# The column group innermost in the first convolution's result and in the taps' matmuls

### What is the reference?

```python
y = relu(batchnorm(einsum('oc,bchw->bohw', conv1_w, x) + conv1_b))   # 64 -> 16 channels
wdyn = einsum('ok,bkhw->bohw', conv2_w, y) + conv2_b                 # 9 taps for each pixel
patches = unfold(x)                                                  # 3x3, zero padded
out = einsum('bckhw,bkhw->bchw', patches, wdyn)                      # x is (8, 64, 64, 64)
```

### What was edited?

The result of the convolution is written to PSUM with the column group `a` innermost, and `y16` keeps that order. The filters' matmuls read `y16` and write PSUM with the same order, so that three-column steps skip groups of four elements. The mask multiplication reads PSUM in the old order, through a rearranged view, and writes `filt` as before.

```diff
             def filters(im, hh, r):
                 b = bank_a.full(dve, im, "filters", hh, r)
-                dve.tensor_tensor(filt[hh].rearrange("p (g r w) -> p g r w", r=PR, w=W)[:, :, r, :],
-                                  psum[0:PK, b, :].rearrange("p (g w) -> p g w", w=W),
-                                  bandmask[:, :].unsqueeze(1).to_broadcast([PK, RG, W]), ALU.mult).then_inc(freed[b], 1)
+                dve.tensor_tensor(filt[hh].rearrange("p (g r a w) -> p g r a w", r=PR, a=WP, w=PW)[:, :, r, :, :],
+                                  psum[0:PK, b, :].rearrange("p (g w a) -> p g a w", a=WP, w=PW),
+                                  bandmask[:, :].rearrange("p (a w) -> p a w", w=PW).unsqueeze(1)
+                                  .to_broadcast([PK, RG, WP, PW]), ALU.mult).then_inc(freed[b], 1)
...
                 b = bank_a.claim(pe, im, "conv", c)
                 pe.matmul(psum[0:Y_HI_ROWS, b, :], bias_rows[:, B_CONV:B_CONV + Y_HI_ROWS], ones3[:, :], start=True,
                           stop=False)
-                pe.matmul(psum[0:Y_HI_ROWS, b, :], conv_w[:, :], xpad[:, 1 + TPC * c:1 + TPC * c + TPC, 1:W + 1],
+                pe.matmul(psum[0:Y_HI_ROWS, b, :].rearrange("p (t w a) -> p t a w", a=WP, w=PW), conv_w[:, :],
+                          xpad[:, 1 + TPC * c:1 + TPC * c + TPC, 1:W + 1].rearrange("p t (a w) -> p t a w", a=WP),
                           start=False, stop=True).then_inc(filled[b], 1)
...
-                y = y16[:, :].rearrange("p (g r a w) -> p g r a w", r=PR, a=WP, w=PW)[:, :, r, :, :]
-                o = psum[0:PK, b, :].rearrange("p (g a w) -> p g a w", a=WP, w=PW)
+                y = y16[:, :].rearrange("p (g r w a) -> p g r w a", r=PR, a=WP, w=PW)[:, :, r, :, :]
+                o = psum[0:PK, b, :].rearrange("p (g w a) -> p g w a", a=WP, w=PW)
                 for k in range(3):
-                    mm = pe.matmul(o[:, :, :, k::3], tap_w[:, hh, r, k, :, :].rearrange("p i j -> p (i j)"),
-                                   y[:, :, :, k::3], start=True, stop=True)
+                    mm = pe.matmul(o[:, :, k::3, :], tap_w[:, hh, r, k, :, :].rearrange("p i j -> p (i j)"),
+                                   y[:, :, k::3, :], start=True, stop=True)
                 mm.then_inc(filled[b], 1)
```

### Where does the old version spend its time?

One profiled execution on the slowest core, in us unless ns is written; L12 is line 12 of the kernel. 1 busy time (PEld: TensorE's weight loads), 2 busy tenths in 40 slices (PEclk: granted clock), 3 DMA queues, 4 the chain that ended last, 5 costly groups with the idle time before them and its releaser, 6 DMA issues.

```text
span 766.1 us, 16903 instructions
## 1 busy us (share of the span) xinstructions
PE 664.9 (87%) x6201; PEld 470.7 (61%) x6201; DVE 610.6 (80%) x1486; ACT 539.1 (70%) x921; POOL 445.2 (58%) x650
## 2 busy tenths in 40 slices
PE   2868774987499999999999999999999878988887
PEld 0555753675367776767676667667766756564534
DVE  7766857898899898999898989998999878784311
ACT  1122332785488888798979897989798878889852
POOL 0066239827981899188927893689358952723300
PEclk9888767998699999999999999999999999999999
DMA  5251019000500052005200430043000300030123
GB/s 86 67 81 36 3 42 126 1 2 1 79 2 9 16 92 57 9 16 86 63 9 16 72 77 8 16 72 76 2 21 18 78 2 21 18 75 22 44 68 69
DMA packets 60982, 31.68 MB, mean 41 GB/s; under 512 B 42660, under 2 KB 55780, under 8 KB 60900
## 3 DMA queue, kind: packets, MB, share of 16 engines
q1 hardware_dynamic: 59628, 30.59, 21.4%
q10 hardware_dynamic: 1272, 0.01, 0.1%
HBM read 20.09 MB, written 10.50 MB: 40 GB/s over the span
## 4 chain that ended last, share of the span: by engine, by line
PE 35%; DVE 29%; ACT 17%; issue 8%; POOL 8%; DMA 3%; SPq 1%; ACTq 0%; POOLq 0%; DVEq 0%
ACT normed L600 6%; DVE bn L829 4%; PE psum L1052 3%; PE psum L1200 3%; PE psum L1195 3%; DVE ge_lo L944 3%; PE psum L1181 3%; POOL st L494 2%; PE psum L1144 2%; DVE zn L840 2%; PE psum L1094 2%; DMA expert_w<-gelu 2%; DVE y L806 2%; PE psum L1207 2%; DVE z L917 2%
## 5 line engine op out<-in xcount | busy, mean ns | idle before, releaser
L484 POOL TENSOR_TENSOR st<-bn 128x16 f32<-128x16 f32 x48 | 27.0, 564 | 220.3 <-DVE bn L829 219.8
L494 POOL TENSOR_TENSOR st<-st,neg_half 128x16 f32<-128x16 f32 x48 | 141.9, 2957 | 3.8
L613 ACT ACTIVATE gelu<-psum,b_col 128x512 f32<-128x512 f32 x128 | 84.1, 686 | 17.5 <-PE psum L1168 11.4
L600 ACT ACTIVATE normed<-h,st 128x64 f32<-128x64 f32 x256 | 87.0, 431 | 0.0
L944 DVE TENSOR_TENSOR ge_lo<-gelu,ge_hi 128x1024 f16<-128x1024 f32 x64 | 79.0, 1235 | 9.0 <-ACT ge_hi L618 8.4
L829 DVE BATCH_NORM_STATS2 bn<-h 128x6 f32<-128x64 f32 x512 | 70.2, 216 | 3.5 <-ACT h L562 3.2
L618 ACT ACTIVATE ge_hi<-gelu 128x1024 f16<-128x1024 f32 x64 | 67.7, 1058 | 5.9
L1200 PE MATMUL psum<-hid_b,ew 128*128 128x512 f32 x128 | 66.8, 606 | 2.9 <-ACT hid_b L626 2.7
L1195 PE MATMUL psum<-hid_a,ew 128*128 128x512 f32 x128 | 66.5, 602 | 0.4 <-ACT hid_a L622 0.3
L556 ACT ACTIVATE xpatch<-psum 108x512 f32<-108x512 f32 x64 | 36.4, 594 | 43.1 <-PE psum L1060 42.7
L1207 PEld LDWEIGHTS psum<-fo_w,hid_c 128*128 128x128 f32 x512 | 61.8, 192 | 0.8
(11 more groups left out here) (208 smaller groups left out, 1868.1 us busy)
## 6 DMA issues: line engine op xcount, KB each, us to landing
ew<-expert_w SPq DMA_DIRECT2D x64, 129.0 KB, 2.1
out<-h SPq DMA_DIRECT2D x64, 128.0 KB, 2.4
xpad<-in_x SPq DMA_DIRECT2D x8, 288.0 KB, 5.5
xpad<-in_x SPq DMA_DIRECT2D x8, 272.0 KB, 4.4
xpad<-in_x SPq DMA_DIRECT2D x8, 256.0 KB, 6.4
expert_w<-sp SPq DMA_DIRECT2D x2, 1024.0 KB, 11.5
xpad<-in_x SPq DMA_DIRECT2D x8, 240.0 KB, 6.4
z3T<-in_constants SPq DMA_DIRECT2D x1, 134.0 KB
```

The source lines that it names most:

```text
L494: link(pool.tensor_tensor(s[:, 7, :], s[:, 6, :], neg_half[:, 0:HT], ALU.pow))
L600: ins = act.activation(u[:, t - HT * g, :], v[:, t, :], ACT.Identity, scale=s[:, 7, t:t + 1], bias=s[:, 1, t:t + 1])
L613: act.activation(gelu[:, u % 2, f, :], psum[:, b, :], ACT.Gelu, bias=b1_col[:, f:f + 1]).then_inc(freed[b], 1)
```

### How long did it take before?

| | |
|---|---|
| median of three timed runs | 768.32 us (766.06 to 978.88) |
| the profiled execution's own time | 767.93 us |
| its span | 766.1 us |
| TensorE busy | 664.9 us, 87% |
| VectorE busy | 610.6 us, 80% |
| ScalarE busy | 539.1 us, 70% |
| GpSimd busy | 445.2 us, 58% |
| filters' matmuls (L1052), share of the chain that ended last | 3.4% |
| the mask (L823), 64 executions | 42.3 us busy, 686 ns each |

### Did it help?

The kernel now needs 1.2% less time.

The changed kernel took 760.88 us in the median of 13 runs (755.41 to 762.27), the kernel before 768.48 us. The ratio of the two is 0.988, with a 95% interval of 0.9858 to 0.9901, which is 9.2 us; the two medians are 7.6 us apart. The forecast was 760.5 us. The profiled execution of the changed kernel took 755.41 us, the fastest of its 13, so its span of 753.6 us overstates the gain against the 766.1 us of before.

The account below looks back on a forecast made before the run. The prediction took TensorE to bound the filters' stretch, with VectorE close behind. Gains of 5.5 us (five warm images), 1.3 us (first) and 1.2 us (second) sum to 8 us: from 768.48 us to 760.5 us, range 752 to 770 us.

Parts of the forecast that it names:

- The size of the excess: Filters' matmuls: 0.20 us of a group's 0.41 us on TensorE put down to the strides, 1.6 us per image.
- The cap by VectorE: Filters' stretch: VectorE has only 0.70 us to spare, so 1.1 us for each of five warm images, 5.5 us.
- The first of the five images: Filters' stretch of the first of five warm images: a gain of 1.1 us, as for each of the five.
- The first three images: Filters of the first images: 1.3 us from the first, 1.2 us from the second, nothing from the third.
- The sum: Whole kernel: 5.5 us from five warm images, 1.3 and 1.2 us from the first two, 8 us in all.
- The convolution: Convolution's two fp32 passes, writing PSUM four elements apart: 0.43 us a pass, expected unchanged.
- The mask, the strongest way to a slower kernel: Mask's strided PSUM read: expected free; else 0.36 us more each, about 778 us; slower by over 2%: 0.09.

### Why the prediction came out right

**The main cause.** The filters' matmuls were slow because they wrote PSUM and read SBUF with a stride of three elements. With runs of four on both sides a group of three matmuls occupies TensorE for 0.24 us instead of 0.41. Over eight groups that spares 1.38 us of TensorE in an image, and the steady period at full clock, from one image's reduction `kmx` to the next one's, fell by 1.43 us, from 78.50 to 77.07. From the second image's `kmx` to the seventh's the kernel before took 393.9 us and the changed one 385.1 and 385.2 us in two profiles. Of these 8.7 us, 5.7 are the gain of the last four periods, 2.1 are from the first, and 0.9 are a fall of the clock that the profile of before has in its second period and the changed kernel's has not. The timed gain is 9.2 us (ratio 0.988).

**The size of the excess: right, its reading untested.** The prediction put 0.20 us of a group's 0.41 us down to the two strides; 0.17 us went. It did not say which stride counted. With the write in runs and the read still three apart a group took 0.33 us; with the read in runs and the write three apart 0.40 us, hardly faster than before; with both in runs 0.24 us. So the change had to touch both sides. Half of it, the read alone, gained nothing measurable (ratio 0.9986, interval 0.9961 to 1.0012).

**The cap by VectorE: the term that was mis-sized.** The prediction counted 1.1 us for each of the five images whose filters run in the steady order (images 4 to 8), because VectorE had only 0.70 us to spare in the stretch of the filters. How 1.1 follows from the 1.6 us of TensorE and these 0.70 us it does not say. In four of the five periods the gain was 1.43 us. In the stretch itself the cap nearly held: it shrank from 15.35 to 14.40 us, and of these 0.95 us 0.70 are idle time of VectorE, which is gone; the chain moved from TensorE to VectorE. But the gain did not end with the stretch. In the kernel before the chain then went on through ScalarE, up to the exponential for the keys, which started at 405.09 us, 8.14 us after the reduction `kmx`; after the change that exponential starts 7.71 us behind `kmx`. ScalarE works through its queue there almost without a pause in both kernels, and relative to `kmx` it is some 0.4 us further on after the change: its last activation ahead of the softmax starts 4.27 us behind `kmx` instead of 4.69. That is where another 0.43 us per image came from: TensorE's lead over VectorE was not lost but spent later.

**The first of the five images: mis-sized further.** Its period took 2.1 us less, 76.86 and 76.94 us instead of 78.98. Of these, 0.98 us are the stretch of its filters, where the chain of before ran through all eight filter groups and which shrank from 15.31 to 14.33 us. The rest arose before it, and no run isolates the reason; it may be scatter, as the changed kernel with a third of the filters' matmuls left out took 78.55 us for the same period.

**The first three images: not confirmed.** The prediction counted 2.5 us for the first two and nothing for the third, whose chain ran through VectorE's masks. The filters of the first two lie ahead of the first `kmx`, which started 2.5 and 0.8 us earlier in the two profiles of the changed kernel. Those of the third lie between the first `kmx` and the second, a period that took 1.5 us less in one profile and 2.7 us more in the other. So the second `kmx` started 4.0 us earlier and 1.9 us later than in the kernel before. The order in which the first images, the preparation and the store of the experts' weights meet varies from one execution to the next by more than the gain that was sought there.

**The sum: in part luck.** The prediction added 5.5 us for the five images and 2.5 us for the first ones. The profiles show 8.7 us for the five, of which 7.8 without the fall of the clock. What came before them gained 4.0 us in one and lost 1.9 us in the other, and from the seventh `kmx` to the end, where no filters are computed and the prediction counted nothing, the changed kernel took 0.3 and 1.4 us more than the one profile of before. The mechanism was right, the term for the five images too small, and terms of either sign around it brought the sum close to the timed gain.

**The convolution: right.** Its fp32 passes occupy 0.87 us for 512 columns whether they write PSUM in order or four apart. That is some 0.43 us a pass, about as much as 512 fp16 columns written with a stride of three (0.40 us). The Trainium skill, page "SBUF — State Buffer", section "Door 1: The DMA port swizzle", says that PSUM has lines of 8 bytes and that any non-contiguous PSUM pattern slows matmuls down considerably. The trace agrees for the fp16 filters written three apart (0.40 us against 0.24 us). It does not agree for the fp32 convolution, nor for fp16 filters written in runs of four with gaps between them, whose 0.24 us are close to the 0.21 us of a 512-column matmul written in order.

**The mask, the strongest way to a slower kernel: it did not come.** The price was taken from a reduction over strided SBUF and put on a strided PSUM read. The mask took 678 ns with its PSUM operand four elements apart and 689 ns with it in order, so the strided read costs nothing here.

**What bounds it now.** With a third of the filters' matmuls left out (an estimated 0.54 us of TensorE) the changed kernel's period fell by only 0.17 us; with the mask halved (2.0 us of VectorE) by 0.22 us; with both by 0.54 us. The two engines share the stretch, and past that the period is set by other work, which these runs do not name.

### What carries over to other kernels?

Read a matmul's price from the start of the next one and compare it with a dense matmul of as many columns beside it: of that difference, 0.20 us here, 0.17 us went. A stride on the output and one on the moving operand (here `y16`) can cover each other, so correct both in one change and don't judge either alone. A strided output added nothing to the fp32 convolution, whose passes were as slow already. When the engine that bounds a stretch is relieved and the next one seems to cap the gain, follow the chain past the stretch, because the relieved engine's lead may pay later.

### What did the runs show that was not expected?

- The strides' costs do not add: 0.40 us for a strided write, 0.33 us for a strided read, 0.41 us for both, 0.24 us for neither, each for 512 fp16 columns in three matmuls. The Trainium skill, page "SBUF — State Buffer", section "Door 1: The DMA port swizzle", counts a stride in SBUF as free as long as two accesses hit each line of 16 bytes. At 6 bytes from one element to the next the trace shows 0.33 us instead of 0.24.
- In some images the granted clock falls to 1.2 GHz in the attention stage, for some 3 us, and the image takes 0.9 to 1.3 us longer: 78.58 against 77.64 us in the kernel with only the write in runs, 77.84 against 76.86 us with the mask halved, 77.82 against 76.53 us with both reliefs. TensorE had idled shortly before for 0.87 us in the first of these kernels; in the kernel before it idled for 0.97 us at the same place and the clock did not fall. So that idle time does not decide it alone. Two falls or three in one execution are worth as much as a whole experiment here.
- Two profiles of the same changed kernel differ by 7.1 us, of which 5.9 us have arisen by the second image; each steady period agrees within 0.03 us between the two. Where the cause lies in the steady part, the period tells theories apart that the whole time of four runs, with intervals of 0.6% to each side, does not.
